# A mixer and a routed expert layer on one core: the choice of the experts moves from the middle of one half-step to the end of the half-step ahead of it

**Trace summary.** How to read it: one execution, slowest core, us unless ns; L and a number is a source line. 1 busy time by engine, 2 the same in 40 slices (tenths; PEclk the granted TensorE clock), 3 DMA queues, 4 the chain that set the end, 5 groups by cost and what they waited for, 6 DMA issues and landing times. The chain is left out here.

```text
span 1964.9 us, 35852 instructions
## 1 busy us (share of the span) xinstructions
PE 1641.0 (84%) x10690; PEld 1366.5 (70%) x10690; DVE 1331.5 (68%) x3318; ACT 1094.0 (56%) x2278; POOL 989.4 (50%) x940
## 2 busy tenths in 40 slices
PE   6648999999999998999899987328888888886698
PEld 4326777777777777777777775318888877886465
DVE  6746888888888888888888875434444444443488
ACT  2326676767676767676676754325555555554222
POOL 2102434656556565656565655554555555555343
PEclk8778999999999999999999998559999999998799
DMA  7520111212112221212121211555555555552898
GB/s 271 177 96 26 36 37 35 71 67 72 65 58 72 65 69 62 75 62 75 57 78 59 75 51 65 213 173 174 172 163 160 164 160 165 155 164 93 335 399 325
DMA packets 147897, 240.24 MB, mean 122 GB/s; under 512 B 25645, under 2 KB 94509, under 8 KB 147537
## 3 DMA queue, kind: packets, MB, share of 16 engines
q1 hardware_dynamic: 122368, 168.45, 26.9%
q0 software_dynamic: 25344, 69.50, 9.6%
HBM read 130.51 MB, written 109.48 MB: 122 GB/s over the span
## 5 line engine op out<-in xcount | busy, mean ns | idle before, releaser
L2082 POOL DMA_INDIRECT ys_dram<-byo,bids x272 | 260.9, 959 | 248.4 <-DVE bids L2062 121.1
L1433 DVE SCALAR_TENSOR_TENSOR cv<-xc,convw,cv 128x256 f32<-128x256 f32 x576 | 300.0, 588 | 17.6 <-ACT cv L1293 17.3
L990 POOL DMA_INDIRECT xs_dram<-rows,dest x256 | 269.4, 1052 | 77.5 <-issue 68.3
L115 PE MATMUL bank<-wh,bhh 128*128 x544 | 165.0, 303 | 31.1 <-ACT bhh L1987 15.1
L2044 DVE TENSOR_TENSOR bff<-bgs,bank 128x256 f32<-128x256 f32 x136 | 57.3, 421 | 165.1 <-ACT bgs L1994 121.2
L2035 DVE TENSOR_TENSOR bhl<-bank,bhh 128x512 fp32r<-128x512 f32 x136 | 94.0, 691 | 101.4 <-ACT bhh L1987 70.2
L117 PE MATMUL bank<-wh,bhl 128*128 x544 | 157.6, 290 | 2.5 <-issue 2.5
L116 PE MATMUL bank<-wl,bhh 128*128 x544 | 157.7, 290 | 0.6 <-issue 0.6
L115 PEld LDWEIGHTS bank<-wh,bhh 128*128 128x128 f32 x544 | 107.5, 198 | 42.6 <-issue 42.2
L1987 ACT ACTIVATE bhh<-bank 128x512 fp32r<-128x512 f32 x136 | 84.1, 618 | 95.1 <-PE bank L1920 65.8
L2011 ACT ACTIVATE byo<-bank,bws 128x256 f32<-128x256 f32 x272 | 117.0, 496 | 30.5 <-PE bank L117 25.3
(11 more groups left out here) (268 smaller groups left out, 5326.9 us busy)
## 6 DMA issues: line engine op xcount, KB each, us to landing
bx<-xs_dram SPq DMA_DIRECT2D x272, 129.0 KB
cy<-ys_dram SPq DMA_DIRECT2D x32, 1024.0 KB, 12.8
px<-in_x SPq DMA_DIRECT2D x16, 512.0 KB, 5.2
h_t<-phT SPq DMA_DIRECT2D x16, 512.0 KB, 4.1
hT<-h_t SPq DMA_DIRECT2D x32, 256.0 KB
xr<-in_x SPq DMA_DIRECT2D x32, 256.0 KB
x_dram<-xr SPq DMA_DIRECT2D x32, 256.0 KB, 2.0
h_dram<-h SPq DMA_DIRECT2D x32, 256.0 KB
```

The source lines that it names most:

```text
L115: pe.matmul(out, a_hi, b_hi, start=start, stop=False, skip_group_check=True)
L990: pool.indirect_dma_start(out=xs_dram[:, :], out_offset=bass.IndirectOffsetOnAxis(ap=dest[p][:, CH * b + c, k:k + 1], axis=0), in_=rows[b] ...
L1433: dve.scalar_tensor_tensor(cv[b][:, m, :], xc[b][:, m, tap:tap + GROUP], convw[:, m, tap:tap + 1], cv[b][:, m, :], ALU.mult, ALU.add).then ...
L2082: pool.indirect_dma_start(out=ys_dram[:, :], out_offset=bass.IndirectOffsetOnAxis(ap=ids[u % XBUF][:, n:n + 1], axis=0), in_=yo[u % YBUF][ ...
```

**Timings so far.**

| | us |
|---|---|
| median of 3 runs (lowest, highest) | 1981.32 (1977.49, 1987.79) |
| the profiled execution's own time | 1966.88 |
| its span in the profile | 1964.9 |
| TensorE busy | 1641.0 (84%) |
| VectorE busy | 1331.5 (68%) |
| ScalarE busy | 1094.0 (56%) |
| GpSimd busy | 989.4 (50%) |

**Computes.**

```python
def reference(x, ...):
    h = layernorm(x) * (1 + ca) + sa
    x = x + ga * mixer(h)              # y = mamba2(h) + h;  y = y + a * sigmoid(gate);  layernorm(y)
    h = layernorm(x) * (1 + cb) + sb
    return x + gb * ffn(h)

def ffn(xt):
    scores = sigmoid(xt @ gate_w.T)                       # tokens x 16
    biased = scores + gate_b
    _, idx = top_k(biased, 4)
    w = take_along_axis(scores, idx, axis=-1)
    w = w / sum(w, axis=-1, keepdims=True) * 2.5
    y = sum over the chosen experts e of w_e * (silu(gate_e(xt)) * up_e(xt)) @ w2_e.T
    return y + shared_expert(xt)
```

**Change tried.** In the list of VectorE `choose` leaves the place between `times_end` and the GLU's `gated`. A new argument `picked` runs it at the very end of a step's second half-step, one half-step earlier than before, behind the second pair of the convolution of group `first`. It handles the same group as before, and there is one for each of the same 15 groups; the last group's choice stays in the code behind the steps. `assign` and `read_positions` stay where they are, and the other engines' lists do not change (they take the argument and ignore it).

```diff
@@ halves @@
                 half(None if last else (0, i + 1), (1, i), (0, i), soon=None if last else (1, i + 1),
                      routed=(1, i - 1, 1 - p),
                      placed=(i - 2, p) if chosen else None, copied=(0, i - 2, p) if chosen else None,
-                     sent=(1, i - 3, 1 - p) if sent else None, late=(0, i - 2, p) if last else None)
+                     sent=(1, i - 3, 1 - p) if sent else None, late=(0, i - 2, p) if last else None,
+                     picked=(i - 1, 1 - p))
@@ half of VectorE @@
                         for c in range(CH):
                             times_dt(*second, c)
                             times_end(*second, c)
-                    if chosen:
-                        choose(dve, *chosen)
                     if placed:
                         assign(dve, *placed)
                     if tail:
...
                         conv(*first, 1)
                     if chosen:
                         read_positions(dve, *chosen)
+                    if picked:
+                        choose(dve, *picked)
```

More of the change, by code:

```diff
@@ L1059, in store_h2, with half @@
                     sp.dma_start(step(h2_dram, b, g), h2[b][p][:, :, :]).then_inc(h2_stored[b], 16)
-                def half(first, second, tail, soon=None, routed=None, chosen=None, placed=None, copied=None, sent=None, early=None, late=None):
+                def half(first, second, tail, soon=None, routed=None, chosen=None, placed=None, copied=None, sent=None, early=None, late=None, picked=None):
                     if soon:
```

**After the run.** The kernel now needs 2.1% more time.

The changed kernel took 2024.21 us (median of 10 runs, 2016.77 to 2038.69) against 1985.19 us (10 runs) for the kernel before: ratio 1.0211, 95% interval 1.018 to 1.0242. It is slower by about 2%, inside the forecast range. Its profiled execution took 2033.55 us with a span of 2031.4 us; that of before had a span of 1964.9 us, so these two traces stand 66.5 us apart, more than the medians (39 us): the traced execution of before lies 18.3 us under its median and that of the changed kernel 9.3 us over its own.

What follows compares the result with a forecast made beforehand. The prediction took late hand-overs to TensorE in the mixer as the bound. Two overlapping chains, about 2.0 and 2.4 us, were taken as 2.2 us a step, 15 x 2.2 = 33 us slower: 2014 us, range 1996 to 2032 us.

Steps and rivals of the forecast that it cites:

- Where the kernel is bound: Mixer steps: no engine is full, TensorE is busiest and stands still at late hand-overs, so order counts, not summed work.
- What the old place gives back: Ahead of TensorE's transposes of y2: its 1.38 us wait is the most returned, about 1.4 us a step.
- What the new place costs first: Shift, normalize, transposes of x2: 4.07 us less 0.7 slack, about 3.4 us later; about 2.0 us remain after the returned wait.
- The scatters and the state: GpSimd's scatters behind VectorE's new state, which comes some 3.6 us later; this second chain leaves about 2.4 us.
- my 2.2 us a step: Mixer step: net loss taken from the two overlapping chains, about 2.0 and about 2.4 us.
- all of 33 us: Whole kernel: the predicted loss, 15 steps x 2.2 us.
- The rival: Mixer: shorter later waits absorb the late start, leaving 15 x 1.4 = 21 us gain, 1960 us; faster by over 0.5%: 0.05.

**Why the prediction held, and which term it missed.**

The measured cause has two parts. At the end of a half-step the choice of the experts stands directly ahead of the hand-overs with which VectorE opens the next one, and TensorE waits for the first of them: 3.12 us instead of 0.32 ahead of the transposes of x2. And in that wait TensorE's granted clock falls, so that the matmuls behind it run slower. With the kernel before, the changed one and the changed one with TensorE kept busy through its wait run side by side, the change cost 48.4 us (1976.29 to 2024.68 us) and keeping TensorE busy gave 27.0 of them back (1997.71 us). A half-step with the positions became 4.4 us longer on average in these traces (547.6 us for 14 of them, 486.7 us before), and the half-steps between them stayed at 32.1 us. In the first measurement the time went from 1985.19 to 2024.21 us.

- **Where the kernel is bound.** I said that no engine is full in the mixer and that hand-overs decide. VectorE's busy time did not grow (1331.5 and 1325.2 us), and yet the kernel lost 2%. That held.
- **What the old place gives back.** I took 1.4 us, TensorE's wait ahead of the transposes of y2. That wait went from 21.7 to 2.6 us over the steps. With the work added at the new place and the choice left at the old one as well, 1.26 us of it remained in a half-step. That held.
- **What the new place costs first.** I took the choice at 4.07 us less 0.71 us of slack at ScalarE: the transposes of x2 about 3.4 us later. The choice takes 3.46 us at its new place, and the transposes came 2.80 us later. The chain was right and the term 0.6 us too large.
- **The scatters and the state.** I expected GpSimd's chain through the state to leave about 2.4 us. Where the clock stayed up, the state's decay on GpSimd began 2.2 us later than before (21.6 us into the half-step instead of 19.4), and the idle time ahead of it shrank from 1.15 to 0.29 us: the chain held. TensorE's wait for the new state grew (7.7 to 13.8 us in all), and the last part of that half-step grew by 0.9 us. There the sum was 2.8 less 1.5 plus 0.9, which is 2.2 us: 36.06 us for the half-step against 33.86 before. That is my 2.2 us a step, in the one half-step of the changed kernel's second trace that kept its clock. With TensorE kept busy through the wait, the 8 half-steps without a fall took 36.4 us on average, against 34.2 us for the 11 without a fall in the kernel before, which is 2.2 us as well.
- **The step that failed: the clock.** The sum had no term for it. Around TensorE's wait of 3.1 us the granted clock fell in 13 of 14 half-steps (in all 14 in the changed kernel's first trace), to a mean of 0.87 to 0.96 of full over the half-step, and the same matmuls took 5.1 us on average between the transposes of x2 and the GLU instead of 3.04. With 13 otherwise useless matmuls in that wait, the transposes started as late as before, that stretch was back at 3.04 us in all 14, and the kernel took 1997.71 instead of 2024.68 us. So of the 48.4 us lost, 27.0 are clock and 21.4 are schedule and what clock the kernel with the extra matmuls still lost.
- **How much of the hit is luck.** I had put all of 33 us down to schedule. In the half-steps without a fall that term is borne out (14 x 2.2 = 31 us), but the kernel times show only 21.4 us of it, as the half-steps between and the part behind the steps came out some 8 us shorter with the extra matmuls than before, and the traced execution of before lies 7.5 us under its median. With the missing clock term of 27.0 us added, the sum would have been 60 us and the forecast 2041 us, above the range. So the time of 2024 us fell into the range partly because one term was missing and another came out smaller as a whole.
- **The rival.** I had named as the way to a faster kernel that the late start would be absorbed, at 1960 us. It is not: the half-step that kept its clock is still 2.2 us longer. The part of it about the later waits did come true, but only for 1.5 us (6.55 us instead of 8.10 from the GLU to the transposes of y2).

How far the first hand-over alone is the culprit stays open. With the choice behind the shift of the third norm instead of ahead of it, TensorE waited 2.0 us at the router's logits in place of 3.1 us at the transposes, and with it behind the addition of h as well, 2.59 us at the second exponents: each of these places at the head of the half-step delays some hand-over. The half-steps with the positions were shorter there than in the changed kernel, 36.6 and 37.2 us in the median, but those between them longer, 34.2 us instead of 32.1, and the steps as a whole took 1058.8 and 1058.9 us against 1065.6. Their ratios to the kernel before (1.0083 and 1.0023) are from a set of runs in which that kernel took 2031.85 us and in which neither it was traced nor the changed kernel run, so they can't be set against 1.0211.

**What to carry to other kernels.**

Moving work on an engine with idle time costs nothing only where the next hand-over behind the new place has slack of that size: read it as the gap between the releasing row's end and the receiver's start (here 0.7 us for about 3.5 us of work). A receiver that is itself waited for gives no further slack: TensorE's wait of 0.3 us was added to. Price a new wait of TensorE twice, by its length and by the slower matmuls that may follow. To part the two on the chip, put matmuls whose result is overwritten into the wait: what comes back is what the clock cost on the path.

**What the hardware showed that I had not expected.**

In the second trace of the changed kernel TensorE's wait was 3.12 to 3.50 us in 14 half-steps, 3.13 or 3.14 in ten of them. One of these ten kept a granted clock of 1.00; 13 of the 14 read 0.87 to 0.96 and took from 36.9 to 41.8 us. Shorter waits came ahead of a fall too: 2.0 us with the choice behind the shift,

```profile
417.81:454.34 36.53, 32.89 (x212) 27.37 (x213) 27.89 (x74) 23.10 (x47) 20.41 (x19) 0.95 0.19 62
```

and in the kernel before, in 3 of 14 half-steps, 1.3 or 1.4 us followed by another 0.5 to 2.5 us. The other 11 had the wait of 1.1 to 1.7 us as well and kept their clock. The Trainium skill, "TensorE: Matmul & The Clock Gate", Part 1, says that the activity monitor runs free of the kernel's work, so that the moment of a change varies; the spread behind equal waits agrees with it.

The median of the kernel before also differed by 2.8% between two sets of runs (1976.29 and 2031.85 us), more than the change itself. The kernel with the extra matmuls, traced in both, differed by 18.0 us in span, 13.0 of them behind the steps. Only kernels of one set can be compared.
